# Counted edge groups of a two-layer graph network re-cut from four parts into six, with a longer ring of one-hot tiles

## The chip, the core and the metric

One core of one Trainium2 chip runs the whole kernel in one launch. The metric is device microseconds (us) of one execution. The runs of the kernel before gave 8999.34, 8997.44 and 8995.82 us, a median of 8997.44. One more execution was profiled. It took 9003.28 us, of which 9001.3 us lie between its first and its last instruction.

## The reference, cut to what matters

A graph of 12500 nodes with 128 features and 400000 edges, sorted by destination, passes through a two-hop mean aggregation (the SAGE layer) and then through an equivariant message layer.

```python
def _sage_conv(h, src, dst, W_l, W_r, b, num_nodes):
    msg = h[src]
    agg = jax.ops.segment_sum(msg, dst, num_segments=num_nodes)
    deg = jax.ops.segment_sum(jnp.ones_like(dst, dtype=h.dtype), dst, num_segments=num_nodes)
    agg = agg / jnp.maximum(deg, 1.0)[:, None]
    return agg @ W_l + h @ W_r + b
...
h = jnp.maximum(_layernorm(x, axis=-1), 0.0)
x = x + _L0_gnn_ref(h, edge_index, ...)      # two _sage_conv, a relu between them
h = jnp.maximum(_layernorm(x, axis=-1), 0.0)
x = x + _L1_gnn_ref(h, edge_attr_3, edge_weight, src, dst, 12500, ...)
```

The destinations are drawn as 12500 times the square of a uniform number, so nodes with low numbers have many edges and nodes with high numbers have few. Sources are uniform.

## The kernel before, in words

The 400000 edges are 3125 tiles of 128 edges. A tile's edges stand along the partitions. The sums over edges of both hops are made in two ways.

**Sparse groups.** Five tiles make a group. GpSimd (POOL) gathers the source rows by one indirect transfer per tile (`gather_tiles`, L712), VectorE (DVE) makes a one-hot of 64 destination places (L706), and TensorE (PE) multiplies rows by one-hot (`sum_tiles`, L717) into one bank of PSUM; DVE adds the window to the node table (L730). In the first pass, `first_pass`, ScalarE (ACT) also makes a half-width copy of the one-hot (L1098), PE counts edges with it (L722), and DVE and PE enter the counts in a degree table (L734, L735, L1020). Three slots (`R3`) are used in turn for indices, rows and one-hots: SyncE loads the indices of group p only when group p-3 has been summed, and POOL gathers p when they are there.

**Counted blocks.** The first tiles of the list, with the densest destinations, are not gathered. A block covers up to 128 destination columns and is cut into groups; `Part` gives, for a range of the list, tiles per group, columns of nodes per group (`width`), groups per block, blocks, and how many sparse groups are worked off during the block's counting (`before`) and during its table products (`after`).

```python
PARTS = [Part(5, 6, 21, 3, 8, 4), Part(4, 8, 16, 5, 5, 4), Part(3, 10, 12, 9, 5, 4), Part(2, 10, 12, 24, 3, 3)]
```

That is 315 + 320 + 324 + 576 = 1535 counted tiles in 41 blocks; the other 1590 tiles are 318 sparse groups. For every counted tile DVE makes two f16 one-hots (L986: the source row, 128 wide; L987: source column and node, 100 times `width` wide); PE multiplies them (L1049, two halves per tile) into a pair of PSUM banks that counts edges per source and node; when a group is done ACT copies it to `counts` (`evict`, L1108). Two pairs of banks alternate. When the block is counted, ACT sends `counts` to DRAM (L1119, 3.2 MB) and PE multiplies it with the whole node table (`apply`, L1064, 100 matmuls). ACT takes the sums (L1126), PE turns them into the right columns with the one-hot `merge` (L1079), and DVE adds them to the node table (`keep_block`, L730) and prepares the block's degree entry (L734, L735; PE L1055).

The order on each engine is written out by hand: every engine runs its own loop over blocks (`each_block`), and `shares` spreads the sparse groups over the units. One-hots of counted tiles go into a ring of four (`KR`). DVE, at the start of a block, makes the first group's one-hots, then calls `keep_block` for the block before, which begins with a wait for that block's merge, then goes on.

The second pass (`second_pass`) repeats the products for the second hop. ACT reloads the counts block by block in ten parts (L1395), PE multiplies (L1352), and all 318 sparse groups are gathered, multiplied and added again. The edge lengths and directions of the message layer are worked out in 125 rounds beside it (`squared_norms`, `directions`, `embeddings` on DVE, a square root and an exponential on ACT at L1432 and L1434, transposes on PE at L1374). Blocks go in pairs: each pair carries 15 sparse groups (8 and 7) and 6 rounds, and the last block what is left, 18 groups and 5 rounds.

After each pass, `late_edges` handles edges that lie outside their window. Its loops run at least once. Then follow the message layer over all 3125 tiles and the output.

## Time and profile before

| | us |
|---|---|
| median of three runs | 8997.44 |
| profiled execution | 9003.28 |
| its span | 9001.3 |
| PE busy | 7822.6 (87%) |
| POOL busy | 6402.7 (71%) |
| DVE busy | 4514.7 (50%) |
| ACT busy | 2120.4 (24%) |

The page of the profile gives busy times per engine; a gather on POOL counts as busy only while it is being issued, so POOL's share is lower than the share in which it has work. The stretches of the span are: setup to 107 us; layer norm to 233; the first pass to 2640, with its blocks ending at 2537; an intermediate stage to 2786; the second pass to 4793; an intermediate stage to 4900; message layer and output to 9001. In a row of gathers or matmuls the number behind the bar is the time in which at least one of them ran, then the mean of one in ns, then the engine's idle time ahead of them and what ended it.

### The profile page before, as it was taken

How to read it: one execution, taken by the hardware profiler on the slowest of the kernel's cores; microseconds unless marked ns; L12 is line 12 of the kernel's file. 1: busy time of each engine (PE TensorE's matmuls, PEld its weight loads, DVE VectorE, ACT ScalarE, POOL GpSimd, SP SyncE). 2: the span in 40 equal slices, each digit the busy share in tenths (PEclk: the TensorE clock that was granted, in tenths of full speed). 3: DMA queues.
4: the chain of work that ended last, by engine and by line, in shares of the span. 5: the costliest groups of instructions: out<-in, count | busy, mean ns of one | idle time of the engine just before them, and what ended most of it. 6: DMA issues, size and time to landing. Idle time of an engine off the chain costs nothing. (4 is left out here: it accounts for less than half of the span.)

```text
span 9001.3 us, 156131 instructions
## 1 busy us (share of the span) xinstructions
PE 7822.6 (87%) x44932; PEld 5771.7 (64%) x44932; DVE 4514.7 (50%) x12940; ACT 2120.4 (24%) x3391; POOL 6402.7 (71%) x6520
## 2 busy tenths in 40 slices
PE   3899889898967777777776999999999999999999
PEld 2444445555555455555545788888888888888888
DVE  7666454444422222222224566665666556666663
ACT  3222222333323222222222111111111112111112
POOL 3777777777756777777773677777777777777773
PEclk8899999999978888888886788988888889888888
DMA  4222333333335555555543222222222222222222
GB/s 159 77 88 86 108 91 120 118 117 117 116 97 163 133 135 134 135 134 134 135 121 96 65 58 58 58 58 58 58 58 58 58 58 58 58 58 58 58 58 86
DMA packets 655564, 830.52 MB, mean 92 GB/s; under 512 B 403024, under 2 KB 453921, under 8 KB 649425
## 3 DMA queue, kind: packets, MB, share of 16 engines
q0 software_dynamic: 202080, 414.26, 17.5%
q10 hardware_dynamic: 151834, 300.84, 10.5%
q1 hardware_dynamic: 301526, 114.06, 5.1%
q8 instruction: 43, 0.70, 0.0%
q14 instruction: 81, 0.66, 0.0%
HBM read 620.97 MB, written 207.61 MB: 92 GB/s over the span
## 5 line engine op out<-in xcount | busy, mean ns | idle before, releaser
L712 POOL DMA_INDIRECT arena<-up_tab,edge_i x3125 | 2948.8, 944 | 977.8 <-issue 932.5
L712 POOL DMA_INDIRECT rows<-h_tab,idx x1590 | 1741.8, 1095 | 634.0 <-issue 460.5
L712 POOL DMA_INDIRECT rows<-o_tab,idx x1590 | 1520.7, 956 | 489.8 <-issue 470.2
L1572 PEld LDWEIGHTS psum<-onehot,arena 128*128 128x128 f32 x12500 | 1646.6, 209 | 290.6 <-issue 100.2
L1572 PE MATMUL psum<-onehot,arena 128*128 128x64 f32 x12500 | 1612.7, 289 | 47.0 <-DVE arena L1618 46.7
L717 PE MATMUL psum<-hot,rows 128*128 128x64 f32 x6380 | 982.8, 310 | 727.4 <-DMA rows<-o_tab,idx 314.4
L717 PEld LDWEIGHTS psum<-hot,rows 128*128 128x128 f32 x6380 | 913.7, 223 | 840.4 <-issue 826.9
L1562 PE MATMUL psum<-M,work 128*128 128x256 f32 (+1 forms) x3750 | 1037.0, 422 | 0.0
L1562 PEld LDWEIGHTS psum<-M,work 128*128 128x128 f32 x3750 | 791.9, 226 | 298.1 <-issue 189.9
L1352 PE MATMUL psum<-arena 128*128 128x384 bf16 x4100 | 933.4, 387 | 7.9 <-DMA arena<-count_tab 7.9
L1049 PE MATMUL psum<-key_hot,row_hot 128*128 128x500 f16 (+2 forms) x3070 | 734.5, 359 | 107.6 <-DVE key_hot L987 75.4
L1597 ACT ACTIVATE work<-psum,MB 128x384 f32<-128x384 f32 x625 | 363.2, 581 | 1793.5 <-PE psum L1543 1788.6
L1064 PE MATMUL psum<-arena 128*128 128x385 bf16 x4100 | 757.7, 345 | 0.0
L1643 DVE TENSOR_TENSOR arena<-arena,psum 128x480 f32<-128x480 f32 x625 | 407.1, 651 | 660.3 <-DMA arena<-up_tab,edge_i 659.8
L1352 PEld LDWEIGHTS psum<-arena 128*128 128x128 f16 x4100 | 476.0, 119 | 337.1 <-issue 182.0
L1601 ACT ACTIVATE work<-psum,MB 128x384 f32<-128x384 f32 x625 | 363.2, 581 | 1387.2 <-PE psum L1550 1387.2
L987 DVE TENSOR_SCALAR key_hot<-iota_k,keys 128x1000 f16<-128x1000 f16 (+2 forms) x1535 | 689.8, 449 | 0.0
L1108 ACT ACTIVATE arena<-psum 128x1000 f16<-128x1000 f32 (+2 forms) x539 | 497.8, 942 | 647.6 <-PE psum L1049 645.2
L1543 PE MATMUL psum<-embT,M 40*128 40x128 f32 x3750 | 639.8, 309 | 11.8 <-DMA embT<-emb_tab 11.8
L730 DVE TENSOR_TENSOR arena<-arena,psum 128x64 f32 (+1 forms) x720 | 162.3, 225 | 913.4 <-PE psum L717 501.0
L1550 PE MATMUL psum<-work,M 128*128 128x384 f32 x1250 | 608.1, 573 | 0.7 <-ACT work L1597 0.7
L1064 PEld LDWEIGHTS psum<-arena 128*128 128x128 f16 x4100 | 407.1, 102 | 304.9 <-issue 60.8
(227 smaller groups left out, 8069.3 us busy)
## 6 DMA issues: line engine op xcount, KB each, us to landing
count_tab<-arena ACTq DMA_DIRECT2D x41, 3200.0 KB
arena<-count_tab ACTq DMA_DIRECT2D x410, 320.0 KB
arena<-up_tab,edge_i POOLq DMA_INDIRECT x3125
rows<-h_tab,idx POOLq DMA_INDIRECT x1590
rows<-o_tab,idx POOLq DMA_INDIRECT x1590
root_tab<-slot_c SPq DMA_DIRECT2D x50, 256.0 KB, 2.2
arena<-root_tab SPq DMA_DIRECT2D x50, 256.0 KB, 2.9
emb_tab<-turned ACTq DMA_DIRECT2D x125, 100.0 KB
```

Of the source, the lines that this page charges most:

```text
L712: pool.indirect_dma_start(out=to[:, D * t:D * (t + 1)], out_offset=None, in_=tab, in_offset=bass.IndirectOffsetOnAxis(ap=nodes[:, t:t + 1] ...
L717: last = nc.tensor.matmul(to[:, 0:W], rows[:, D * t:D * (t + 1)], hot[:, t, :], start=(t == 0), stop=(t == T - 1))
L987: nc.vector.tensor_scalar(key_hot[:, k % KR, 0:H * part.width], iota_k[:, 0:H * part.width], keys[:, 0, k:k + 1], None, ALU.is_equal).then ...
L1049: last = nc.tensor.matmul(to[:, i, 0:half], row_hot[:, k % KR, :], key_hot[:, k % KR, half * i:half * (i + 1)], start=(t == 0), stop=(t == ...
L1064: last = nc.tensor.matmul(bank[4][:, 0:HP - 1], counts[:, h, :], parts[:, h, 0:HP - 1], start=(h == 0), stop=(h == H - 1))
L1108: nc.scalar.activation(counts[:, :, part.width * gi:part.width * (gi + 1)].rearrange("p (a h) j -> p a h j", a=2), build[gi % 2][:, :, 0:h ...
L1352: last = nc.tensor.matmul(bank[2 + side][:, 0:3 * D], counts[:, h, :], parts[:, h, 0:3 * D], start=(h == 0), stop=(h == H - 1))
L1543: last = nc.tensor.matmul(psum_1[:, P * j:P * (j + 1)], M0[:, j, :], embT[:, q % S, :], start=True, stop=True)
L1550: nc.tensor.matmul(psum_2, M1[:, :], hidden1, start=True, stop=True).then_inc(pre2, 1)
L1562: last = nc.tensor.matmul(to[:, 2 * D * j:2 * D * j + n], hidden2[:, P * j:P * (j + 1)], M2[:, 0:n], start=False, stop=(j != 0))
L1572: last = nc.tensor.matmul(sums[:, W * half:W * (half + 1)], msgs[:, q % S, MP * t + D * half:MP * t + D * (half + 1)], onehot[:, q % S, t, ...
L1643: nc.vector.tensor_tensor(m[:, :, 2:8:2, :], v_row, y, ALU.mult).then_inc(product_made, 1)
```

## The change

The parts become six, with two tiles or one tile per group behind tile 635, and narrower columns. There are 1610 counted tiles in 45 blocks and 303 sparse groups. The ring of one-hots is sized by columns, 8100 of them: 13, 10, 11, 9, 13 and 11 tiles in the six parts. `keep_block` moves from the first group to the group `settled(part)`, and the merge one-hot moves with it. In the second pass a pair of blocks carries 12 sparse groups and 5 rounds, and the last block has 39 groups and 15 rounds; since two rounds can now follow each other without a product between them, `embed` first closes the open round. The setup's table of keys is laid out as two tables, places in the arena are moved, and the base table of `late_edges` goes to the arena.

```diff
-PARTS = [Part(5, 6, 21, 3, 8, 4), Part(4, 8, 16, 5, 5, 4), Part(3, 10, 12, 9, 5, 4), Part(2, 10, 12, 24, 3, 3)]
+PARTS = [Part(5, 6, 21, 3, 6, 3), Part(4, 8, 16, 5, 5, 4), Part(2, 7, 18, 9, 4, 2), Part(2, 9, 14, 12, 4, 2), Part(1, 6, 21, 9, 4, 2), Part(1, 7, 18, 7, 4, 2)]
...
-KR = 4
+KEYS = 8100
...
-    key_tab = table("key_tab", [P, 2, DT])
+    key_tab = table("key_tab", [2, P, DT])
...
-                    act.dma_start(key_tab, rel_c[:, 0:2 * DT].rearrange("p (a n) -> p a n", a=2)).then_inc(tables_out, 16)
+                    act.dma_start(key_tab[0], rel_c[:, 0:DT]).then_inc(tables_out, 16)
+                    act.dma_start(key_tab[1], key_rows).then_inc(tables_out, 16)
...
-            late_base, late_at = tile("late_base", [P, GROUPS]), tile("late_at", [1, GROUPS], I32)
+            late_base, late_at = arena[:, spare:spare + GROUPS], arena[0:1, spare + 700:spare + 700 + GROUPS].bitcast(I32)
...
+        def ahead_of(part):
+
+            return KEYS // (H * part.width)
+
+        def sparse_before(part, group):
+
+            return group * part.before // part.groups
+
+        def settled(part):
+            return min(part.groups - 3, -(-ahead_of(part) // part.tiles))
+
+        def key_of(key_hot, part, k):
+            n = H * part.width
+            return key_hot[:, k % ahead_of(part) * n:(k % ahead_of(part) + 1) * n]
...
-                                    if k >= KR:
-                                        dve.wait_ge(tile_used, c + (k - KR + 1))
+                                    if k >= ahead:
+                                        dve.wait_ge(tile_used, c + (k - ahead + 1))
                                     elif begun(b) and k == 0:
                                         dve.wait_ge(tile_used, c)
...
-                                if gi == 0 and begun(b):
-                                    keep_block(b - 1, p - 1)
-                                if gi == 1:
+                                if gi == settled(part):
                                     if begun(b):
-                                        dve.wait_ge(merged, b)
-                                        dve.sem_inc(dve_waited, 1)
+                                        keep_block(b - 1, p + (sparse_before(part, gi) - 1))
                                     nc.vector.tensor_scalar(merge[:, :], iota_b[:, :], block_off[:, ds(b, 1)], None, ALU.is_equal).then_inc(merge_made, 1)
...
-                                if gi == 1 and begun(b):
+                                if gi == settled(part) + 1 and begun(b):
                                     pe.wait_ge(block_hots_made, b)
...
-                PAIR, ROUNDS, LAST = 15, 6, DB - 1
-                EACH = (8, 7)
+                PAIR, ROUNDS, LAST = 12, 5, DB - 1
+                EACH, ROUNDS_EACH = (6, 6), (3, 2)
...
+                            def close_rounds():
+                                for e in open_round:
+                                    directions(e0 + e)
+                                    embeddings(e0 + e)
+                                open_round.clear()
...
                             def embed(e):
+                                close_rounds()
                                 squared_norms(e0 + e)
                                 squared_offsets(e0 + e)
                                 open_round.append(e)
```

## Rows read from the trace of the kernel before

**Rows 1.** Stages: length, then PE, PEld, DVE, ACT, POOL busy; PE clock, DMA share, GB/s.

```profile
233.00:519.00 286.00, 248.75 (x1527) 140.88 (x1528) 193.14 (x822) 58.38 (x103) 221.74 (x187) 0.91 0.27 80
519.00:877.00 358.00, 327.23 (x1897) 172.67 (x1896) 222.74 (x883) 87.79 (x130) 261.02 (x225) 0.95 0.30 89
877.00:1444.00 567.00, 486.44 (x2909) 281.42 (x2908) 294.79 (x1087) 146.13 (x198) 434.22 (x405) 0.93 0.33 100
1444.00:2537.00 1093.00, 982.69 (x6023) 574.44 (x6021) 526.84 (x1964) 350.45 (x456) 771.39 (x720) 0.96 0.37 116
2537.00:2640.00 103.00, 39.61 (x217) 35.07 (x217) 21.38 (x83) 5.24 (x12) 58.39 (x61) 0.52 0.18 44
...
2786.00:4793.00 2007.00, 1476.23 (x8130) 1018.80 (x8130) 553.42 (x1965) 507.06 (x788) 1520.47 (x1590) 0.82 0.51 131
```

**Rows 2.** Gathers on POOL, one line for each stage of rows 1, same order.

```profile
L712 POOL DMA_INDIRECT rows<-h_tab,idx x187 | 221.8, 1186 | 65.6 <-issue 56.0 <-DMA idx<-in_edge_cols 9.6
...
L712 POOL DMA_INDIRECT rows<-h_tab,idx x225 | 261.5, 1162 | 97.2 <-issue 65.5 <-DMA idx<-in_edge_cols 31.7
...
L712 POOL DMA_INDIRECT rows<-h_tab,idx x405 | 435.5, 1075 | 133.1 <-issue 118.5 <-DMA idx<-in_edge_cols 14.6
...
L712 POOL DMA_INDIRECT rows<-h_tab,idx x720 | 772.0, 1072 | 321.9 <-issue 205.6 <-DMA idx<-in_edge_cols 116.4
...
L712 POOL DMA_INDIRECT rows<-h_tab,idx x56 | 53.8, 961 | 17.1 <-issue 15.8 <-DMA idx<-in_edge_cols 1.2
...
L712 POOL DMA_INDIRECT rows<-o_tab,idx x1590 | 1520.7, 956 | 489.8 <-issue 470.2 <-DMA idx<-in_edge_cols 19.7
```

**Rows 3.** Matmuls and copies grouped by form; stages 1444:2537 (three), 519:877 (one), 233:519 (two).

```profile
L1064 PE MATMUL psum<-arena 128*128 128x385 bf16 x2400 | 430.8, 339 | 0.0
L1049 PE MATMUL psum<-key_hot,row_hot 128*128 128x500 f16 x1151 | 296.0, 388 | 69.8 <-DVE key_hot L987 50.4 <-ACT arena L1108 16.8
L1108 ACT ACTIVATE arena<-psum 128x1000 f16<-128x1000 f32 x288 | 279.5, 1006 | 219.1 <-PE psum L1049 217.3 <-issue 0.4
...
L1049 PE MATMUL psum<-key_hot,row_hot 128*128 128x400 f16 x639 | 148.8, 334 | 7.8 <-DVE key_hot L987 5.6
...
L1049 PE MATMUL psum<-key_hot,row_hot 128*128 128x300 f16 x630 | 124.9, 309 | 12.6 <-DVE key_hot L987 5.5 <-issue 0.4
L1108 ACT ACTIVATE arena<-psum 128x600 f16<-128x600 f32 x63 | 42.5, 675 | 138.4 <-PE psum L1049 138.4
```

**Rows 4.** Start of one block (PE by time), and DVE's wait there, stage 1444:2537.

```profile
1722.39 1.14 PE L1049 MATMUL psum<-key_hot,row_hot 128*128 128x500 f16 x4 [1.90 <-DVE key_hot L987]
...
DVE arena L730 <- PE psum L1079: 131.2, 24, 5.6
```

**Rows 5.** A gather by time, and one-hots by time in a wide and a narrow part.

```profile
1727.42 4.69 POOL L712 DMA_INDIRECT rows<-h_tab,idx  x1 [0.30 <-issue]
...
1729.09 0.24 DVE L986 TENSOR_SCALAR row_hot<-iota_k,keys 128x128 f16<-128x128 f16 x1
...
1729.65 0.24 DVE L986 TENSOR_SCALAR row_hot<-iota_k,keys 128x128 f16<-128x128 f16 x1
...
270.07 0.24 DVE L986 TENSOR_SCALAR row_hot<-iota_k,keys 128x128 f16<-128x128 f16 x1
...
270.52 0.24 DVE L986 TENSOR_SCALAR row_hot<-iota_k,keys 128x128 f16<-128x128 f16 x1
```

**Rows 6.** Second pass, stage 2786:4793: PE's groups, and one wait of DVE's.

```profile
L1352 PE MATMUL psum<-arena 128*128 128x384 bf16 x4100 | 933.4, 387 | 7.9 <-DMA arena<-count_tab 7.9
L717 PE MATMUL psum<-hot,rows 128*128 128x64 f32 x3170 | 519.3, 324 | 528.5 <-DMA rows<-o_tab,idx 310.5 <-DVE hot L706 196.3 <-issue 21.5
L1374 PE MATMUL psum<-ident,embs 128*40 128x128 f32 x620 | 96.3, 290 | 0.0
...
DVE lens L1275 <- ACT lens L1432: 674.3, 119, 10.8
```

**Rows 7.** Setup on DVE by time: one part's share.

```profile
48.86 1.26 DVE L360 TENSOR_TENSOR arena<-arena,iota_w 1x1080 f32<-1x1080 f32 x1
```

More of the change, by code:

```diff
@@ L186, in program @@
             late_c = wide[1][:, 0:C]
-            narrow_i = [arena[:, 7400 + 1600 * i:7400 + 1600 * i + DT].bitcast(I32) for i in range(2)]
-            high = arena[:, 10600:10600 + DT]
-            group_first, group_limit, block_first = arena[:, 0:DG], arena[:, 600:600 + DG], arena[:, 1200:1200 + DB]
-            node_row = arena[0:1, 2100:2100 + DB * BW]
-            nodes = arena[:, 1250:1250 + DB]
-            nodes_i = [arena[:, 1300 + 50 * i:1300 + 50 * i + DB].bitcast(I32) for i in range(2)]
-            least_r, base_r, limit_r = (arena[0:GP, 1400 + 30 * i:1400 + 30 * i + ST] for i in range(3))
-            least_ri = arena[0:GP, 1500:1500 + ST].bitcast(I32)
-            most = arena[0:GP, 1530:1533]
-            first5, most5, late5, last5, diff5 = (arena[0:GP, 1540 + 10 * i:1540 + 10 * i + S] for i in range(5))
-            bounds = arena[0:1, 1600:1603]
-            group_row = arena[0:1, 1610:1610 + 0 + 400]
-            sparse_n = [arena[0:W, 7400 + 400 * i:7400 + 400 * i + SG] for i in range(3)]
-            group_p3 = arena[0:GP, 1650:1650 + S].bitcast(I32)
+            narrow_i = [arena[:, 8100 + 1650 * i:8100 + 1650 * i + DT].bitcast(I32) for i in range(2)]
+            high, key_rows = wide[2][:, 0:DT], arena[:, AG + 3200 * 7 + DT:AG + 3200 * 7 + 2 * DT]
+            group_first, group_limit, block_first = arena[:, 0:DG], arena[:, 850:850 + DG], arena[:, 1700:1700 + DB]
+            node_row = arena[0:1, 2300:2300 + DB * BW]
+            nodes = arena[:, 1750:1750 + DB]
+            nodes_i = [arena[:, 1800 + 50 * i:1800 + 50 * i + DB].bitcast(I32) for i in range(2)]
+            least_r, base_r, limit_r = (arena[0:GP, 1900 + 30 * i:1900 + 30 * i + ST] for i in range(3))
+            least_ri = arena[0:GP, 2000:2000 + ST].bitcast(I32)
+            most = arena[0:GP, 2030:2033]
+            first5, most5, late5, last5, diff5 = (arena[0:GP, 2040 + 10 * i:2040 + 10 * i + S] for i in range(5))
+            bounds = arena[0:1, 2100:2103]
+            sparse_n = [arena[0:W, 8100 + 400 * i:8100 + 400 * i + SG] for i in range(3)]
+            group_p3 = arena[0:GP, 2150:2150 + S].bitcast(I32)
             OUT1 = [(WOA, 64, 0, 0), (WOB, 0, 1, 1), (WOB, 64, 1, 2)]
@@ L390, in _ @@
                     vec.scalar_tensor_tensor(out=rel_c[:, 0:DT], in0=out_c[:, 0:DT], scalar=4096.0, in1=rel_c[:, 0:DT], op0=ALU.mult, op1=ALU.add)
-                    then(vec.tensor_copy(rel_c[:, DT:2 * DT], a))
+                    then(vec.tensor_copy(key_rows, a))
                     dve.sem_inc(tabled, 1)
@@ L863, in first_pass @@
                 keys = tile("keys", [P, 2, most_tiles])
-                key_hot, row_hot = tile("key_hot", [P, KR, most_keys], F16), tile("row_hot", [P, KR, P], F16)
+                most_ahead = max(ahead_of(p) for p in PARTS)
+                key_hot, row_hot = tile("key_hot", [P, KEYS], F16), tile("row_hot", [P, most_ahead, P], F16)
                 iota_k, iota_b = tile("iota_k", [P, most_keys], F16), tile("iota_b", [P, BW])
@@ L975, in body @@
                             dve.wait_ge(keys_in, b * 16 + 16)
+                            ahead = ahead_of(part)
                             def make(gi):
@@ L1322, in body @@
                             parts_steps(apply, n, sparse, rounds, embed)
-                            for e in open_round:
-                                directions(e0 + e)
-                                embeddings(e0 + e)
+                            close_rounds()
                         each_pair(dve, body)
```

19 lines of the change are left out of this document (8 added, 11 removed).

## The prediction

> **What bounds the kernel now.** I read the stages first [rows 1], then the gathers stage by stage [rows 2], then PE's groups [rows 3, 6], then single stretches by time [rows 4, 5]. In the first pass the reader is to see two engines near their limit at once: PE is busy for 86 to 91% of the four block stages, and POOL has nearly no time in which it waits for anything but its own next issue. POOL waits for an index load for only 9.6, 31.7, 14.6 and 116.4 us in these stages [rows 2]. In the second pass PE is busy for 74% and POOL waits for indices for 19.7 of 2007 us [rows 1, 2]: that pass is POOL's, at (1520.7 + 470.2) / 1590 = 1.252 us per gather, 1.262 with the waits.
>
> So a price in POOL time comes first. A gather away from the counted tiles takes 961 ns (956 in the second pass) [rows 2]. In the block stages its mean is 1186, 1162, 1075 and 1072 ns. The surplus divided by the counted tiles made there is (1186 - 961) x 187 / 315 = 0.134 us, then 0.141, 0.143 and 0.139 us. It is a cost per counted tile, nearly the same whatever the width: DVE's one-hots hold POOL up. The issue time is (56.0 + 65.5 + 118.5 + 205.6) / 1537 = 0.290 us per gather. POOL's need in the first pass is therefore 1.251 us per gather and 0.14 us per counted tile: 1590 x 1.251 + 1535 x 0.14 = 2204 us. The five stages last 2407 us [rows 1]; the difference is the 173.5 us of waits for indices and some 33 us at the end (103 less 56 x 1.251), for landing, last sums and the one turn for late edges.
>
> **The change part by part.**
>
> *Fewer gathers, second pass.* 75 gathers leave this pass: 75 x 1.252 = 94 us, if POOL stays the bound. PE's need must be checked, since four blocks come in. It is 1476 us busy [rows 1] and 196.3 us of waits for DVE's one-hots behind the 125 rounds [rows 6], which is 81.6 us per pair of blocks (20.5 pairs), against 94.8 for POOL's 75 gathers. A pair loses three sparse groups at 519.3 / 317 = 1.64 us and one round at 96.3 / 124 + 196.3 / 124 = 2.36 us, and comes to 74.3 us, against 60 x 1.264 = 75.8 us for POOL. That looks like a tie, but 0.82 was the granted clock in this stage against 0.96 where PE was 90% busy [rows 1], and the products took 933.4 / 4100 = 0.228 us each here and 430.8 / 2400 = 0.180 there [rows 3, 6]. When PE idles less I expect the product price to fall to about 0.19, so some 67 us per pair. POOL stays the bound with more waits, twice the present 20 us: a gain of 75 us. The ends are 94 and, with PE at its present clock and a tie, about 16 (in the rivals). The last block takes 39 sparse groups and 15 rounds; it is not short of PE, and DVE waits 674.3 / 119 = 5.7 us for ACT in a round [rows 6], and by my estimate as much again for the rest of the round's chain, while three slots of rows are 3 x 6.3 = 19 us of POOL's work, so I cost it at nothing; without that cover each of five double rounds could cost 5 us.
>
> *Fewer gathers, more counted tiles, first pass: POOL.* 1515 x 1.251 + 1610 x 0.14 = 2120 us, 84 less than before.
>
> The row on the surplus deserves a warning: one gather took 4.69 us while DVE made eight tiles without a pause [rows 5], five times its usual length. The Trainium skill, SBUF — State Buffer, section "Who interferes with whom", says that GpSimd is shut out of the port pair it shares with DVE for the whole of a DVE instruction in a two-port mode, not just slowed. The one long gather agrees with that, the mean of 0.14 us out of the 0.45 to 0.55 us that a tile takes DVE [rows 5] says that most gathers slip through. By the measured mean the 75 added tiles cost POOL 10 us; if every one-hot shut POOL out it would be 0.5 us for each of 1610 tiles, which is a rival below.
>
> *PE.* A block's need before is 982.69 / 24 = 40.9 us in the two-tile stage, 486.4 / 9 = 54.0, 327.2 / 5 = 65.4 and 248.7 / 3 = 82.9 in the others [rows 1]. Count matmuls are 296.0 / 1151 = 0.257, 148.8 / 639 = 0.233 and 124.9 / 630 = 0.198 us at 500, 400 and 300 columns [rows 3]; between them 450 columns give 0.245 and 350 give 0.216. Exchanging the count matmuls of the two-tile block (48 x 0.257 = 12.3) gives, for the new blocks of six sparse groups: two tiles, nine columns, 42.3 us; two tiles, seven columns, 44.1; one tile, six columns, 36.9; one tile, seven columns, 36.4. POOL's need in the same blocks is 30 x 1.251 plus 0.14 per tile: 41.5, 42.6, 40.5, 40.0 us.
>
> *What stands above the greater need.* Before, the period is 1093 / 24 = 45.5 us where PE and POOL need 40.9 each, so 4.6 above; 63.0 against POOL's 61.4, 1.6 above; 71.6 against 65.4, 6.2 above; 95.3 against 92.7 (62 gathers a block), 2.6 above. Where the two tie, each makes the other wait through the three slots.
>
> *The longer ring and the moved keep_block.* Before, DVE made one group and stood at the merge for 131.2 us in 24 blocks; PE then waited 1.90 us for its third tile in the block shown [rows 4], 50.4 us in all [rows 3]. The wait for the merge now comes when PE is already counting, so nobody waits behind it. How far DVE gets is limited by its own order: the next block's first sparse step waits for the old block's last sparse sum, so 13, 10, 10, 8, 6 and 5 tiles are ready in the six parts, 3 to 6 us of DVE work that lies beside the products. SP's load of the next keys still stands ahead of the next index loads, behind the last tile of a block, which comes no later. The gain is 50.4 / 24 = 2.1 us a block; I take 2.5 us above the greater need in two-tile blocks and keep 1.6 in one-tile blocks, where POOL leads by 3.6. With four tiles by eight the count phase followed DVE, and ten tiles ahead at 0.5 us, less what POOL then lacks, take 3 us: 68.5. With five by six, three sparse groups leave PE at 2.0 us each: 76.9 + 2.5 = 79.4.
>
> *ACT.* More groups mean more copies: 788 against 539. A copy is 0.675 us at 600 columns and 1.006 at 1000 [rows 3]. A block of 21 single tiles needs 21 x 0.675 = 14.2 us of ACT in a count phase in which PE needs 8.3 + 4 x 2.0 = 16.3; hidden, but with 2 us left only. Without that cover it would cost up to 2 us in 16 blocks.
>
> *Sum of the first pass.* 3 x 79.4 + 6 for the start, 5 x 68.5, 9 x 46.6, 12 x 44.8, 9 x 42.1, 7 x 41.6, and a tail of 9 sparse groups instead of 12, 103 - 15 x 1.251 = 84 us: 2298 us, 109 less than 2407.
>
> *Setup.* Two more parts: about eight small DVE instructions each, the longest like the 1.26 us of [rows 7], under 4 us together, on the path. Free at best, 6 at worst. The second key store lies beside DVE's next work; the arena places cost nothing, since no wait is added. The message layer and the output are as they were.
>
> *Sum.* -109 - 75 + 4 = -180 us against the profiled execution's 9003.3: 8823. The median shown lies 5.8 lower, so 8817 us; I say **8815**.
>
> **The rivals.**
>
> *Both passes reach POOL's need.* PE's prices for narrow tiles are taken from rows with idle in them, so the tie may not exist. The first pass then is 2120 plus 33 at its end plus some 25 us of waits, 229 less, the second 94 less: 8680. For it: the stage of three tiles per group ran within 1.6 us of POOL's need. Against it: PE at 90%.
>
> *PE keeps the second pass.* The clock does not recover, since PE still waits for one-hots at each round. A pair is 74.3 plus 2 x 2.5 us: 22 x 79.3 + 195 x 1.262 = 1991 us, only 16 less. 8875. For it: 196.3 us of waits for one-hots; against it: 310.5 us of waits for rows that must vanish first [rows 6].
>
> *The one-hots are not ahead in time.* The change would then not do what its words say: DVE reaches the next block only after its last sparse steps, and what stands above the need stays as it was, 4.6 us in the new parts. The four added blocks use up what the gathers gave: 245 + 358 + 438 + 563 + 406 + 312 + 84 = 2406, no gain in the first pass. 8925. For it: a late index load made DVE wait here, and DVE's order of sparse steps is not changed. Against it: with two sparse groups after the counting, DVE is free from the middle of the products on.
>
> *Slower: DVE shuts POOL out.* Longer runs of one-hots without a pause, at the beginning of each block, while POOL must fill three slots. At 0.5 us a tile POOL needs 1895 + 805 = 2700 us, with a surplus of 140 and 33 at the end about 2873, 466 more; 9390 in all. It decides from 0.26 us a tile on, where the first pass alone loses what the second gains. The rule of the Trainium skill named above, taken for every one-hot, leads here. Against it: in the stage with five tiles per group DVE makes 20 tiles at a stretch, broken by sparse steps alone, and its surplus is the lowest, 0.134 us.
>
> **How the numbers follow.** Forecast 0.50 (its own range 8760 to 8855); POOL's need reached 0.14; PE keeps the second pass 0.16; one-hots late 0.13; POOL shut out 0.04; other outcomes, near these, 0.03. The range 8700 to 8920 holds the forecast, the third case and parts of the second and fourth. A measurement of this kernel tells about 0.2%, 18 us, from no change. Only the shut-out case and the worst of the late case pass it upward: faster 0.94, same 0.02, slower 0.04.
>
> Late edges would be dear, as their loops run per window and group. I worked out from the reference's drawn destinations that no edge leaves its window: the largest offsets in the six parts are 4, 7, 6, 7, 5 and 5, below the widths, and no block spans over 100 columns.
>
> **What would show it.** Right: in the second pass POOL at 1.27 us per gather and 1515 of them, PE's clock above 0.9 there; in the first pass no wait of L1049 for L987 at a block's start, DVE's wait for the merge near zero, blocks of one tile near 42 us. Wrong: gathers of over 1.15 us mean in the new stages (DVE shuts POOL out), waits of L717 for one-hots above 250 us in the second pass (PE keeps it), waits of L1049 for ACT's copies above 2 us a block (copies too many), or more than five gathers of late edges.

## The result and the profile after

The changed kernel takes 8958.33 us (median of 7 runs, 8930.52 to 8972.44) where the kernel before takes 8999.22 beside it: a ratio of 0.9949, interval 0.9936 to 0.9963. It is faster, by 41 us and not by 180, and lies 38 us above the range. The profiled execution took 8943.62 us; its span is 8941.6.

First the stages of the changed kernel. They are its six parts in order, the tail of the first pass, and the second pass; the columns are those of [rows 1].

```profile
238.00:506.00 268.00, 225.16 (x1383) 134.54 (x1384) 182.68 (x789) 54.87 (x94) 214.30 (x144) 0.89 0.25 74
506.00:875.00 369.00, 323.26 (x1897) 179.61 (x1895) 222.63 (x883) 88.23 (x130) 291.02 (x224) 0.92 0.28 86
875.00:1303.00 428.00, 376.98 (x2476) 235.54 (x2475) 236.12 (x957) 158.01 (x225) 315.81 (x274) 0.96 0.35 112
1303.00:1832.00 529.00, 487.41 (x3111) 295.99 (x3110) 292.10 (x1077) 199.82 (x252) 369.91 (x359) 0.97 0.38 120
1832.00:2259.00 427.00, 386.59 (x2201) 237.48 (x2199) 165.51 (x682) 144.12 (x252) 281.91 (x273) 0.79 0.35 112
2259.00:2592.00 333.00, 304.38 (x1679) 186.69 (x1677) 120.48 (x478) 122.08 (x175) 211.23 (x210) 0.77 0.35 111
2592.00:2680.00 88.00, 37.26 (x199) 33.02 (x197) 20.73 (x80) 7.94 (x15) 42.65 (x45) 0.54 0.23 64
2817.00:4730.00 1913.00, 1408.85 (x8404) 976.90 (x8404) 543.82 (x1943) 507.80 (x790) 1448.33 (x1515) 0.86 0.55 142
```

Divide each length by its number of blocks and set it beside the forecast:

| part | blocks | forecast us a block | measured | off in all |
|---|---|---|---|---|
| five tiles, 6 columns | 3 | 81.4 (with the start) | 89.3 | +24 |
| four tiles, 8 columns | 5 | 68.5 | 73.8 | +26 |
| two tiles, 7 columns | 9 | 46.6 | 47.6 | +9 |
| two tiles, 9 columns | 12 | 44.8 | 44.1 | -9 |
| one tile, 6 columns | 9 | 42.1 | 47.4 | +48 |
| one tile, 7 columns | 7 | 41.6 | 47.6 | +42 |

The blocks end 140 us later than forecast. From the first gather to the last, the first pass takes 2424.1 us against 2398.0 before: it lost 26 where 109 were to be won. The second pass takes 1938.4 against 2033.0 and won 94.6 where 75 were forecast; the setup costs 5 us (4 forecast). So two places are to be explained: the first two parts, which come *before* the new tile sizes and hold the same tiles as before, and the one-tile blocks, whose granted clock is 0.79 and 0.77 against 0.96 and 0.97 in the two-tile parts.

The gathers of the first two parts and of the first one-tile part:

```profile
L712 POOL DMA_INDIRECT rows<-h_tab,idx x144 | 214.8, 1491 | 55.1 <-issue 42.0 <-DMA idx<-in_edge_cols 13.0
...
L712 POOL DMA_INDIRECT rows<-h_tab,idx x224 | 291.7, 1302 | 78.3 <-issue 65.4 <-DMA idx<-in_edge_cols 12.9
...
L712 POOL DMA_INDIRECT rows<-h_tab,idx x273 | 282.3, 1034 | 144.9 <-issue 76.2 <-DMA idx<-in_edge_cols 68.7
```

The means were 1186 and 1162 ns in the first two [rows 2]. Per counted tile the surplus is now (1491 - 961) x 144 / 315 = 0.242 us and (1302 - 961) x 224 / 320 = 0.239, where 0.134 and 0.141 stood. The timeline of POOL and DVE in a block of the first part shows it:

```profile
338.20 6.82 POOL L712 DMA_INDIRECT rows<-h_tab,idx  x1 [0.30 <-issue]
345.32 0.94 POOL L712 DMA_INDIRECT rows<-h_tab,idx  x1 [0.31 <-issue]
346.57 1.12 POOL L712 DMA_INDIRECT rows<-h_tab,idx  x1 [0.30 <-issue]
347.99 7.27 POOL L712 DMA_INDIRECT rows<-h_tab,idx  x1 [0.30 <-issue]
```

```profile
338.11 0.24 DVE L1003 TENSOR_SCALAR row_hot<-iota_k,keys 128x128 f16<-128x128 f16 x1
338.27 0.36 DVE L1004 TENSOR_SCALAR key_hot<-iota_k,keys 128x600 f16<-128x600 f16 x1
...
344.54 0.36 DVE L1004 TENSOR_SCALAR key_hot<-iota_k,keys 128x600 f16<-128x600 f16 x1
344.82 0.54 DVE L706 SCALAR_TENSOR_TENSOR hot<-idx,sparse_base,iota_w 128x320 f32<-128x320 int32 x1
345.29 0.14 DVE L971 COPY seen<-psum 64x1 f32<-64x1 f32 x1
```

From 338.11 DVE writes fifteen tiles without a pause; the gather that was begun at 338.20 ends at 345.02, as the sparse steps come. The next run begins at 346.05; a gather begun at 346.57 gets through in 1.12 us, and the one after it is held for 7.27 us. In the kernel before, the ring of four lets DVE be at most four tiles ahead of PE, and the gathers of the same stretch were short:

```profile
346.39 1.32 POOL L712 DMA_INDIRECT rows<-h_tab,idx  x1 [2.75 <-DMA idx<-in_edge_cols]
348.02 1.71 POOL L712 DMA_INDIRECT rows<-h_tab,idx  x1 [0.30 <-issue]
350.04 1.55 POOL L712 DMA_INDIRECT rows<-h_tab,idx  x1 [0.30 <-issue]
351.89 1.53 POOL L712 DMA_INDIRECT rows<-h_tab,idx  x1 [0.30 <-issue]
```

DVE's first and last one-hot of a run of fifteen tiles in that stretch, also of the kernel before:

```profile
341.64 0.24 DVE L986 TENSOR_SCALAR row_hot<-iota_k,keys 128x128 f16<-128x128 f16 x1
...
348.07 0.38 DVE L987 TENSOR_SCALAR key_hot<-iota_k,keys 128x600 f16<-128x600 f16 x1
```

So DVE's pace is not what differs: 0.45 us a tile in both kernels, with no pause between tiles in either stretch. What differs is how far DVE may be ahead, and how many gathers are held. Of the gathers in the first two parts, 15 of 412 took over 2.5 us before (67 us in all) and 30 of 367 now (171 us).

Now one-tile blocks. PE by time, from the end of one block to the products of the next (xN: matmuls merged into one row):

```profile
2018.20 1.33 PE L717 MATMUL psum<-hot,rows 128*128 128x64 f32 x10
...
2020.38 0.68 PE L1063 MATMUL psum<-key_hot,row_hot 128*128 128x300 f16 x4
2021.90 0.42 PE L1063 MATMUL psum<-key_hot,row_hot 128*128 128x300 f16 x2 [0.84 <-DVE key_hot L1004]
...
2031.36 1.18 PE L1063 MATMUL psum<-key_hot,row_hot 128*128 128x300 f16 x4
2032.98 1.22 PE L1063 MATMUL psum<-key_hot,row_hot 128*128 128x300 f16 x4 [0.44 <-ACT arena L1122]
...
2035.53 2.40 PE L717 MATMUL psum<-hot,rows 128*128 128x64 f32 x10
...
2044.76 11.01 PE L1078 MATMUL psum<-arena 128*128 128x385 bf16 x50
...
2057.35 8.43 PE L1078 MATMUL psum<-arena 128*128 128x385 bf16 x50
```

After some 10 us of two or four matmuls between short waits, the same work takes nearly twice as long: four count matmuls 1.18 us instead of 0.68, the sums of a group 2.40 instead of 1.33. That is the lower of the clock's two levels (1.2 instead of 2.4 GHz), and it lasts into the first products (11.01 us instead of 8.43). The wait of 0.84 us is put down to DVE, but DVE and ACT say otherwise:

```profile
2013.92 0.36 DVE L1004 TENSOR_SCALAR key_hot<-iota_k,keys 128x600 f16<-128x600 f16 x1
2014.20 0.54 DVE L706 SCALAR_TENSOR_TENSOR hot<-idx,sparse_base,iota_w 128x320 f32<-128x320 int32 x1
2019.74 0.15 DVE L971 COPY seen<-psum 64x1 f32<-64x1 f32 x1 [5.00 <-PE psum L1034]
```

```profile
2020.99 3.97 ACT L1122 ACTIVATE arena<-psum 128x600 f16<-128x600 f32 x6 [2.44 <-PE psum L1063]
2024.86 0.46 ACT L1112 ACTIVATE hot_half<-hot 128x320 f16<-128x320 f32 x1
```

DVE had six tiles ready at 2014.28 (the last of them is shown). PE used two, one for each pair of banks, and then stood until ACT had copied the first (begun at 2020.99, 0.66 us each). Between two sparse groups five or six tiles come in a row; PE counts one in 0.36 us, and ACT copies one in 0.66. Only two copies, one per pair of banks, can be left for the time of the sparse sums.

### The profile page after: what moved, and what is told of

Its sections match the earlier page's. It is cut to its first block and busy times, and to the rows that moved or that the text cites. A ratio compares the mean times of both kernels' runs of the same rounds, so it can differ in the third digit from the quotient of the medians.

```text
span 8941.6 us, 157673 instructions
## 1 busy us (share of the span) xinstructions
PE 7814.8 (87%) x45544; PEld 5835.4 (65%) x45544; DVE 4489.9 (50%) x13025; ACT 2245.6 (25%) x3633; POOL 6308.3 (71%) x6370
## 5 line engine op out<-in xcount | busy, mean ns | idle before, releaser
L712 POOL DMA_INDIRECT rows<-h_tab,idx x1515 | 1718.5, 1134 | 683.2 <-issue 426.9
L712 POOL DMA_INDIRECT rows<-o_tab,idx x1515 | 1448.3, 956 | 467.1 <-issue 440.3
L1588 PE MATMUL psum<-onehot,arena 128*128 128x64 f32 x12500 | 1617.7, 290 | 38.2 <-DVE arena L1634 38.0
L717 PE MATMUL psum<-hot,rows 128*128 128x64 f32 x6080 | 933.2, 309 | 643.9 <-DMA rows<-o_tab,idx 310.3
L717 PEld LDWEIGHTS psum<-hot,rows 128*128 128x128 f32 x6080 | 860.7, 221 | 727.9 <-issue 714.0
L1368 PE MATMUL psum<-arena 128*128 128x384 bf16 x4500 | 921.1, 362 | 7.6 <-DMA arena<-count_tab 7.6
L1078 PE MATMUL psum<-arena 128*128 128x385 bf16 x4500 | 829.1, 346 | 0.0
L1063 PE MATMUL psum<-key_hot,row_hot 128*128 128x300 f16 (+3 forms) x3220 | 696.7, 344 | 135.3 <-ACT arena L1122 78.7
L1122 ACT ACTIVATE arena<-psum 128x700 f16<-128x700 f32 (+3 forms) x788 | 630.6, 836 | 591.9 <-PE psum L1063 577.9
L1368 PEld LDWEIGHTS psum<-arena 128*128 128x128 f16 x4500 | 490.6, 112 | 341.1 <-issue 134.4
L1078 PEld LDWEIGHTS psum<-arena 128*128 128x128 f16 x4500 | 453.0, 103 | 342.9 <-issue 73.5
L1004 DVE TENSOR_SCALAR key_hot<-iota_k,keys 128x600 f16<-128x600 f16 (+3 forms) x1610 | 661.7, 411 | 0.0
L1063 PEld LDWEIGHTS psum<-key_hot,row_hot 128*128 128x128 f16 x3220 | 271.0, 101 | 489.2 <-issue 375.3
```

The lines of the kernel that those rows point to most:

```text
L712: pool.indirect_dma_start(out=to[:, D * t:D * (t + 1)], out_offset=None, in_=tab, in_offset=bass.IndirectOffsetOnAxis(ap=nodes[:, t:t + 1] ...
L717: last = nc.tensor.matmul(to[:, 0:W], rows[:, D * t:D * (t + 1)], hot[:, t, :], start=(t == 0), stop=(t == T - 1))
L1004: nc.vector.tensor_scalar(key_of(key_hot, part, k), iota_k[:, 0:H * part.width], keys[:, 0, k:k + 1], None, ALU.is_equal).then_inc(tile_ma ...
L1063: last = nc.tensor.matmul(to[:, i, 0:half], row_hot[:, k % ahead_of(part), :], key_of(key_hot, part, k)[:, half * i:half * (i + 1)], start ...
L1078: last = nc.tensor.matmul(bank[4][:, 0:HP - 1], counts[:, h, :], parts[:, h, 0:HP - 1], start=(h == 0), stop=(h == H - 1))
L1122: nc.scalar.activation(counts[:, :, part.width * gi:part.width * (gi + 1)].rearrange("p (a h) j -> p a h j", a=2), build[gi % 2][:, :, 0:h ...
```

## The experiments

The ratios are to the kernel before, with the interval of three rounds; the changed kernel stands at 0.9949. Theory A: in the first two parts the ring no longer holds DVE back, and POOL is shut out. Theory B: in the one-tile blocks short gaps lower PE's clock.

**Ring of four in the first two parts.**

```diff
-            return KEYS // (H * part.width)
+            return 4 if part.tiles >= 4 else KEYS // (H * part.width)
```

> The changed kernel with a ring of four one-hot tiles in the first two parts (five and four tiles per group); the other parts keep the long ring. Theory A (DVE, no longer paused by the ring, shuts POOL's gathers out): gathers in the first two stages fall from a mean of 1491 and 1302 ns to about 1190 and 1165, blocks from 89.1 and 73.8 us to about 84 and 70, the whole 30 us shorter than the changed kernel, ratio to the kernel before about 0.992. Rival (the fewer sparse groups or PE set these blocks): gathers may get shorter, blocks do not, ratio stays at 0.995.

Ratio 0.9881 (0.9858 to 0.9903), 8896.31 us. The first two stages and their gathers:

```profile
238.00:480.00 242.00, 223.66 (x1383) 118.93 (x1384) 181.47 (x778) 54.97 (x94) 172.52 (x140) 0.97 0.27 81
480.00:824.00 344.00, 318.08 (x1894) 169.51 (x1892) 226.88 (x894) 87.79 (x130) 242.32 (x224) 0.97 0.30 93
```

```profile
L712 POOL DMA_INDIRECT rows<-h_tab,idx x140 | 173.0, 1236 | 70.7 <-issue 39.6 <-DMA idx<-in_edge_cols 31.1
...
L712 POOL DMA_INDIRECT rows<-h_tab,idx x224 | 242.8, 1084 | 101.9 <-issue 65.7 <-DMA idx<-in_edge_cols 36.1
```

The blocks fall to 80.7 and 68.8 us, which is what the prediction had for them (81.4 and 68.5), the gathers to 1236 and 1084 ns. 51 us come back, all that these parts were off. Gathers over 2.5 us fall to 6 of 363. PE's clock there rises too, from 0.89 and 0.92 to 0.97, but PE is busy for nearly as long (223.66 and 318.08 us against 225.16 and 323.26), so the clock accounts for 7 of the 51 us at most.

**All slots, but paced.** The same could come from fewer slots, or from `keep_block`, which the shorter ring moves from group 3 to group 1. Here both stay, the ring keeps its slots and DVE may use all of them ahead of the block's start; once the block runs it waits as if there were four.

```diff
-                                        dve.wait_ge(tile_used, c + (k - ahead + 1))
+                                        dve.wait_ge(tile_used, c + (k - (4 if part.tiles >= 4 else ahead) + 1))
```

> The changed kernel with all its ring slots, but in the first two parts DVE, once past the first ringful of a block, waits until it is at most four tiles ahead of PE. If DVE's pauses are what lets POOL through (theory A in its narrow form), gathers of the first two stages come to 1150 to 1300 and 1080 to 1200 ns and the blocks to about 82 and 70 us, ratio 0.989 to 0.991. If the long run at the block's start does the damage, gathers stay above 1350 and 1250 ns, blocks at 87 and 73 us, ratio 0.994 or more.

Ratio 0.9893 (0.9876 to 0.991); the two parts take 81.4 and 71.4 us a block, the gathers 1242 and 1161 ns. So it is the limit on DVE's lead, and not the number of slots or the place of `keep_block`, that lets POOL through. How a limit does that while DVE writes its tiles at the same pace stays open. The effect is well clear of the spread between kernels: the two parts together take 586 to 600 us in the ten kernels of this document with the ring of four, 601 with this pacing, and 637 to 655 in the three with the long ring and the same groups.

**The ring alone**, with the parts, groups and rounds of before.

```diff
-PARTS = [Part(5, 6, 21, 3, 6, 3), Part(4, 8, 16, 5, 5, 4), Part(2, 7, 18, 9, 4, 2), ...]
+PARTS = [Part(5, 6, 21, 3, 8, 4), Part(4, 8, 16, 5, 5, 4), Part(3, 10, 12, 9, 5, 4), Part(2, 10, 12, 24, 3, 3)]
```

> The long ring and the moved keep_block alone, with the four parts, the sparse groups and the rounds of the kernel before. Theory A: gathers in the first two stages above 1300 ns, their eight blocks not shorter than before (95 and 71.6 us); in the two-tile stage the wait of PE for the third tile goes, 1 to 2 us less a block; the whole between 0 and 40 us shorter, ratio 0.996 to 1.000. Rival (the longer ring is a gain everywhere, the loss lies with the parts): all four stages shorter, 80 us or more, ratio 0.991 or less.

Ratio 1.0047 (1.0031 to 1.0064): slower, and by more than expected. The blocks of five tiles rise from 95.2 to 102.1 us with gathers of 1319 ns, those of three tiles from 63.0 to 65.6. The blocks of four tiles did not follow (71.7 us, gathers 1185 ns, where over 1300 were expected), so a long lead does not hold the gathers up everywhere alike. The two-tile blocks went from 45.6 to 44.4: this is what looking ahead gives by itself, 1.2 us a block where I had taken 2.1.

**The parts alone**, with the ring of four and `keep_block` in the first group, as before.

```diff
-            return KEYS // (H * part.width)
+            return 4
...
-                                if gi == settled(part):
+                                if gi == 0 and begun(b):
```

> The new parts, sparse groups and rounds alone, with the ring of four and keep_block at the first group as in the kernel before. Theories A and B: gathers in the first two stages at 1190 and 1165 ns; second pass 95 us shorter as in the changed kernel; one-tile blocks at 48 us or more with the clock below 0.85; two-tile blocks 1 to 2 us longer than in the changed kernel; ratio 0.993 to 1.000. Rival (the long ring is what makes one-tile blocks slow): one-tile blocks at 43 us or less, ratio 0.985 or less.

Ratio 0.9968 (0.9956 to 0.9979). The first two parts are back at 80.6 and 68.9 us, the one-tile blocks at 51.4 and 51.1, clock 0.73. Without the longer ring and the moved `keep_block` the one-tile blocks are 4 us worse, so the two help there. The two-tile blocks, expected to be 1 to 2 us longer, take 47.6 and 44.7 us, against 47.6 and 44.1 in the changed kernel.

**A filler in the one-tile blocks.** Two matmuls after each counted tile, into columns of a bank that nothing reads; only PE's time and clock change.

```diff
                                     last.then_inc(tile_used, 1)
+                                    if part.tiles == 1:
+                                        for _ in range(2):
+                                            nc.tensor.matmul(table_bank[:, BW:BW + 300], iota_k[:, 0:P], iota_k[:, 0:300], start=False, stop=False)
```

> The changed kernel with two added matmuls of 300 columns after each counted tile of the one-tile parts, on constant data into unused columns of PSUM; nothing reads them. Theory B (PE idles behind ACT's copies in short gaps, its clock falls to half and stays low into the products): granted clock in the one-tile stages from 0.79 and 0.77 to over 0.93, their blocks from 47.6 us to about 43, 70 us less in all, ratio about 0.987, in spite of 672 added matmuls. Rival (ACT's copies, or the index loads behind three slots, set these blocks whatever the clock): the clock rises, the blocks stay above 46 us, ratio 0.994 or more.

Ratio 0.9905 (0.9879 to 0.9931), 8903.05 us. The one-tile stages:

```profile
1838.00:2236.00 398.00, 366.85 (x2585) 240.50 (x2584) 165.78 (x683) 144.20 (x252) 292.27 (x273) 0.99 0.38 120
2236.00:2547.00 311.00, 282.90 (x1925) 181.79 (x1922) 118.95 (x478) 120.10 (x175) 221.54 (x211) 0.97 0.38 119
```

42 more matmuls a block, and PE is busy for less: 366.85 us instead of 386.59. The clock is 0.99 and 0.97, the blocks take 44.2 and 44.4 us instead of 47.4 and 47.6, some 51 us in all. Theory B holds, though 43 us a block had been expected. (The added matmuls are 2 x 315 = 630, not 672 as the expectation has it.)

**One filler instead of two**, on top of the short ring.

> The kernel with the ring of four in the first two parts and one extra matmul of 300 columns after each counted tile of the one-tile blocks instead of two. If any matmul into the gap does it, the clock stays above 0.9 and the blocks come to 43 to 44 us, a little under the 44.6 with two, since 20 matmuls fewer are issued, ratio 0.983. If the gap must be filled nearly whole, the clock is between 0.8 and 0.9 and the blocks between 45 and 47 us, ratio 0.986.

Ratio 0.9829 (0.9809 to 0.9849), 8857.05 us. With one filler the clock is 0.96 in both stages:

```profile
1781.00:2184.00 403.00, 359.23 (x2400) 226.93 (x2399) 166.12 (x682) 144.28 (x252) 287.79 (x272) 0.96 0.37 119
2184.00:2497.00 313.00, 273.15 (x1799) 171.41 (x1799) 120.60 (x478) 120.11 (x175) 215.41 (x210) 0.96 0.37 118
```

The blocks take 44.8 and 44.7 us, as with two. Matmuls overlap in the rows, so the 54.5 us that the fillers cover cannot simply be taken off. PE's other matmuls cover 343.6 us by themselves, 38.2 us a block, where they took 43.0 in the changed kernel.

**Short ring and two fillers together.**

> The ring of four in the first two parts and the two added matmuls per counted tile of the one-tile parts, together. If A and B are two separate causes their gains add (each took 50 to 60 us off the changed kernel): first stages as with the short ring alone (80 and 69 us a block), one-tile blocks as with the filler alone (44.3 us), ratio 0.982 to 0.985. If they share a cause (POOL's lateness carried on into the later blocks), the sum is less: ratio 0.987 or more.

Ratio 0.9843 (0.9827 to 0.986), 8860.76 us. The gains add: the causes are two.

**Copies shared with DVE**, to take the copies from ACT: in the one-tile parts DVE copies every odd group, three groups late, in its order.

```diff
+                                if part.tiles == 1:
+                                    for x in range(gi - 3, part.groups if gi == part.groups - 1 else gi - 2):
+                                        if x % 2 and x > 0:
+                                            dve.wait_ge(tile_used, c + (x + 1))
...
+                                            nc.vector.tensor_copy(*copy_of(part, x)).then_inc(by_dve, 1)
```

> Ring of four in the first two parts; in the one-tile parts DVE copies every other group's counts out of PSUM, ACT the rest, and no matmul is added. If ACT's copies are what PE idles behind (theory B), the clock in the one-tile stages rises above 0.9 and their blocks fall from 47.9 to 43 to 45 us, ratio 0.982 to 0.986. Rival (any group this short leaves gaps, by the turn-around between PE and the copying engine): the clock stays below 0.85 and the blocks at 47 us or more, ratio 0.988 or more.

Ratio 0.9979 (0.997 to 0.9989), a miss: the one-tile blocks took 53.0 and 51.3 us at a clock of 0.74. DVE's copies (0.78 us) stand in its order behind the sparse steps, and PE waited for both engines: in one stage 29.1 us for DVE's copies and 23.8 for ACT's. It said nothing on whether ACT's copies make the gaps.

**Half copies.** A direct test, on top of the short ring: in the one-tile blocks ACT copies half the columns and leaves the other counts out, so a copy takes 421 ns at 300 columns. With the short ring alone these blocks take 48.0 and 47.8 us, PE is busy for 43.8 us of them, and the clock is 0.77 and 0.76.

```diff
+                                n = H // 4 if part.tiles == 1 else H // 2
...
-                                    build[gi % 2][:, :, 0:half].rearrange("p a (h j) -> p a h j", j=part.width), ACT.Copy).then_inc(evicted, 1)
+                                    build[gi % 2][:, :, 0:half].rearrange("p a (h j) -> p a h j", j=part.width)[:, :, 0:n], ACT.Copy).then_inc(evicted, 1)
```

> The kernel with the ring of four in the first two parts, and in the one-tile blocks ACT copies only half of each group's counts (300 or 350 columns instead of 600 or 700), so the counts of these blocks are wrong; everything else runs as there. If ACT's copies make the gaps in which the granted clock falls, the one-tile blocks come to 43 to 45 us from 48 at a clock above 0.9, as with the two extra matmuls, and the ratio to the kernel before to about 0.982. If DVE's one-hots or the turn-around of short groups make them, the blocks stay at 46 to 48 us and the ratio at 0.986 to 0.988.

Ratio 0.9904 (0.9888 to 0.9921). The ratio is nearer to the rival's, but neither theory had the rest: the clock rises to 0.88 and PE is busy for only 340.67 / 9 = 37.9 us a block, yet the block grows to 48.8.

```profile
1801.50:2241.00 439.50, 340.67 (x2205) 215.79 (x2203) 164.85 (x682) 98.18 (x252) 283.38 (x270) 0.88 0.34 109
```

```profile
L717 PE MATMUL psum<-hot,rows 128*128 128x64 f32 x540 | 80.8, 303 | 69.1 <-DMA rows<-h_tab,idx 69.0
```

```profile
L712 POOL DMA_INDIRECT rows<-h_tab,idx x270 | 283.4, 1050 | 155.2 <-DMA idx<-in_edge_cols 82.5 <-issue 72.7
```

PE waits 7.7 us a block for rows and POOL 9.2 us for index loads, which wait for free slots. Four sparse groups are summed in a counting that has become short, ahead of POOL; the two in the products then free the three slots too slowly, and POOL stands.

**Half keys.** The opposite part: full copies, and DVE writes half of each key one-hot in these blocks.

```diff
+                                    m = H * part.width // (2 if part.tiles == 1 else 1)
-                                    nc.vector.tensor_scalar(key_of(key_hot, part, k), iota_k[:, 0:H * part.width], keys[:, 0, k:k + 1],
+                                    nc.vector.tensor_scalar(key_of(key_hot, part, k)[:, 0:m], iota_k[:, 0:m], keys[:, 0, k:k + 1],
```

> The same kernel with full copies, and in the one-tile blocks DVE writes only the first half of each key one-hot (300 or 350 columns), so the counts of these blocks are wrong. If ACT's copies make the gaps, the blocks stay at 47 to 48 us and the clock below 0.85; if DVE's one-hots make them, they come to 43 to 45 us at a clock above 0.9, ratio about 0.982. Half of the gain from each would mean that the gaps are of both, ratio near 0.985 in both kernels.

Ratio 0.9889 (0.9873 to 0.9906), blocks of 47.1 and 47.7 us at clocks of 0.80 and 0.76. Cheaper one-hots take 1 us at most off a block and leave PE's busy time at 383.97 / 9 = 42.7 us; shorter copies took it from 43.8 to 37.9. So what costs PE its clock is, for the most part, the length of the copies. The waits do not go with it: ahead of the count matmuls of nine blocks they fell only from 37.9 us to 29.6, and those put down to ACT not at all (22.2 and 24.0). How short a wait must be for the clock to stay, no run here shows.

**An even split** of the six sparse groups in the four last parts, three with the counting and three with the products: in the half-copy kernel, in the one-filler kernel, and alone.

```diff
-Part(2, 7, 18, 9, 4, 2), Part(2, 9, 14, 12, 4, 2), Part(1, 6, 21, 9, 4, 2), Part(1, 7, 18, 7, 4, 2)]
+Part(2, 7, 18, 9, 3, 3), Part(2, 9, 14, 12, 3, 3), Part(1, 6, 21, 9, 3, 3), Part(1, 7, 18, 7, 3, 3)]
```

> The kernel with half copies in the one-tile blocks (their counts are wrong) and the ring of four in the first two parts, with the even split. There the blocks took 48.9 us although PE was busy for 37.8 of them, and PE waited 7.7 us a block for rows while POOL waited 9.2 us for indices. If the uneven split is why, both waits go and the one-tile blocks come to 42 to 43.5 us, ratio about 0.977; if it is something else in the loop of indices, gathers and sums, they stay above 46 us, ratio 0.986.

Ratio 0.9798 (0.9782 to 0.9814). The one-tile stages come to 43.6 and 42.5 us a block, from 48.8:

```profile
1765.00:2157.80 392.80, 339.67 (x2208) 210.97 (x2206) 166.91 (x682) 99.93 (x252) 291.62 (x274) 0.93 0.39 122
2157.80:2455.50 297.70, 261.55 (x1675) 161.11 (x1672) 119.90 (x476) 78.41 (x175) 225.38 (x212) 0.94 0.40 125
```

The uneven split was the bound there. From first gather to last the first pass now takes 2289 us, 109 less than the 2398.0 of before. That is the gain predicted for the first pass, by luck and with half the counts of the one-tile blocks left out. In the kernel with the filler and full copies, though:

> The kernel with the ring of four in the first two parts and one extra matmul per counted tile in the one-tile blocks; in the four last parts three sparse groups go with the counting and three with the products, instead of four and two. Theory C: four groups summed within the short counting run ahead of POOL, so PE waits for rows there, and with two in the products the three slots stay full, so POOL waits for index loads. Then PE's waits for rows and POOL's for indices shrink together, the blocks fall from 47.8, 43.3, 44.7 and 44.8 us to about 44.5, 42, 42.5 and 42.5, and the first pass from 2329 to about 2250 us, ratio near 0.974. Rival: three sparse groups in the products only move the waits there (one-hots of the next block come later, since DVE is at the sparse steps): blocks unchanged within 0.5 us, ratio 0.983.

Ratio 0.9831 (0.9814 to 0.9848), 8846.99 us: no gain over the one-filler kernel. The rival holds here, and theory C falls for this kernel: over the nine blocks of six columns POOL waits 36.7 us for indices, where it was 37.0 with the split of four and two, and PE 18.1 us for rows, where it was 16.6. The blocks stay at 44.8 and 45.8 us.

> The changed kernel with the even split alone. Theory C: the two-tile blocks gain 2 to 3 and 1 to 1.5 us, since both engines wait for each other there; the one-tile blocks gain little, since PE at its low clock is their bound (it waits 1.5 us in nine blocks for rows): 47 us. The first pass loses 30 to 50 us, ratio to the kernel before 0.989 to 0.992. Rival: no gain, ratio 0.995.

Ratio 0.9912 (0.9896 to 0.9929), within what was expected. The two-tile blocks gained 1.0 and 0.3 us, less than expected, the one-tile blocks 1.4 and 0.6, more than expected, at clocks of 0.85 and 0.80. The first two parts took 90.9 and 76.5 us here, 18 us more than in the changed kernel, so the first pass was 9 us shorter (2415.0 against 2424.1) and not 30 to 50.

**Two-tile groups** in place of the one-tile blocks: 1595 counted tiles in 41 blocks, with the short ring.

```diff
-... Part(2, 7, 18, 9, 4, 2), Part(2, 9, 14, 12, 4, 2), Part(1, 6, 21, 9, 4, 2), Part(1, 7, 18, 7, 4, 2)]
+... Part(2, 7, 18, 9, 5, 4), Part(2, 9, 14, 15, 4, 2), Part(2, 10, 12, 9, 4, 2)]
```

> Ring of four in the first two parts; the sixteen one-tile blocks are replaced by three more blocks of two tiles and nine columns and nine of two tiles and ten columns (1595 counted tiles, 41 blocks, 306 sparse groups; the two-tile, seven-column blocks carry five and four sparse groups; the second pass has 15 groups and 6 rounds a pair). Theory B: no stage of the first pass below a clock of 0.9, two-tile blocks at 44 to 45 us, first pass about 2290 us against 2383 with the short ring alone, second pass about 8 us less than 1938, ratio 0.976 to 0.981. Rival (POOL's gathers bound the first pass, whatever the blocks): 306 groups take as long as 303, first pass 2370 us or more, ratio 0.986 or more.

Ratio 0.9863 (0.9846 to 0.9879), not told apart from the short ring alone and less than expected; the blocks of seven columns with nine sparse groups took 65.2 us at a clock of 0.85, and the two-tile blocks in place of the one-tile ones 45.4 and 46.5 us. The second pass was 14 us longer than in the changed kernel (1952.8 us), where 8 us less had been expected.

Of the versions that leave no counts out, the two with one filler stand lowest, 0.9829 and 0.9831; a measurement of this kernel tells them apart neither from each other nor from the 0.9843 with two fillers.

## Why the prediction was wrong, step by step

- **Second pass: right mechanism, mis-sized.** 75 gathers left, and POOL stayed the bound with 26.8 us of waits for indices. The gain was the upper end, 94.6 us; I had taken off 20 for a near tie. PE's products came to 921.1 / 4500 = 0.205 us, between the 0.228 of before and the 0.19 I expected, and the waits for one-hots, on which the rival rested, did not grow (187.0 us against 196.3 [rows 6]). The granted clock rose to 0.86, not above 0.9.

```profile
L1368 PE MATMUL psum<-arena 128*128 128x384 bf16 x4500 | 921.1, 362 | 7.6 <-DMA arena<-count_tab 7.6
L717 PE MATMUL psum<-hot,rows 128*128 128x64 f32 x3020 | 452.5, 305 | 496.6 <-DMA rows<-o_tab,idx 306.7 <-DVE hot L706 187.0 <-DVE arena L730 2.6
```

- **POOL's price of 0.14 us per counted tile: the step that failed first.** I took it as a constant because four stages agreed on it. In all of them the ring of four kept DVE within four tiles of PE, and the change removed just that. It became 0.24 us in the two first parts, and cost 51 us. The shut-out that I held as a rival with a chance of 0.04, at 0.5 us a tile, came about at half that price in 8 of 45 blocks, close below its deciding point of 0.26. My reason against it ("20 tiles at a stretch, broken by sparse steps alone") was true of the rows, where fifteen tiles stand without a pause and the gathers beside them are short, but it was no evidence for a lead of 10 or 13 tiles. Nor is the price fixed by the lead alone: with leads of 9 to 13 it is 0.08 to 0.17 in the narrow parts.

- **One-tile blocks: PE's need was taken at full clock.** I forecast 36.9 us and measured 386.59 / 9 = 43.0. The price of 0.198 us a matmul came from a stage of 0.91 [rows 1, 3]. "ACT's copies are hidden, with 2 us left" is the sentence that failed, and it failed by its form: I compared sums over a whole counting, where the cover ends after two groups, one for each pair of banks. The sum was short besides: it left out ACT's four half-width copies of one-hots, 0.46 us each, with which ACT's 14.2 us become 16.0 against PE's 16.3. The waits are small (19.7 us for ACT in nine blocks, 22.8 in seven, so 2.2 and 3.3 a block, above the 2 us that the prediction named as a sign); what costs is the clock behind them. With half copies and the even split, at a clock of 0.93 and without fillers, the same matmuls take 339.67 / 9 = 37.7 us, near my 36.9; so the work was priced about right, and some 5 us a block were lost to slow matmuls. A filler gives back 3 us a block in time.

- **What stands above the greater need: mis-sized in one-tile blocks.** With a filler the blocks still take 44.7 us against 42 forecast. PE is busy for 39.9 there, filler included; the rest is waits for copies, rows and one-hots, and 1.6 us above the greater need was too little. The split of four and two sparse groups, which the prediction did not look at, cost 5 to 6 us a block in the kernel with half copies, but nothing in the one with the filler. How these 2.7 us divide among the filler's own time, the copies and the rows stays open.

- **The lookahead: smaller than 2.1 us.** Alone it gave 1.2 us a block in the two-tile blocks of before; in those of the changed kernel it is worth 0.0 and 0.6 us, by the run with the parts alone. No wait for the merge is left on DVE in the narrow parts, as expected; but at a block's start PE now waits 0.84 us for the first copy, where it waited 1.90 us for a one-hot [rows 4].

- **Two-tile parts, setup, tail: near** within 1 us a block, 1 us and 5 us.

The Trainium skill, SBUF — State Buffer, section "Who interferes with whom", states the lock for one instruction: GpSimd is blocked for as long as a DVE instruction in a two-port mode runs. The runs agree that one-hots hold gathers up, and show that with one-hots back to back, none over 0.37 us, a gather can be held for 7.27 us, while beside one-hots just as close, but at most four tiles ahead of PE, gathers took 1.32 and 1.55 us.

The Trainium skill, TensorE: Matmul & The Clock Gate, section "A second HAM failure mode: psum-queue depth-cycling", says that PE, cycling through PSUM banks and idle for moments between groups, can swing between its two clock levels. The one-tile blocks agree: 0.79 as they are, 0.96 with one filler matmul a tile.

## What to carry to other kernels

A price read as a mean holds as long as the limits under which it was read: before a limit on one engine's lead is removed, ask who was living on it, and here that was POOL, behind DVE. A copy out of PSUM is hidden only as far as the number of banks reaches, so compare it with the matmuls between two of its waits and not with a whole stage. Short waits of a nearly full PE are to be priced at what they do to its clock: here, with waits for copies of 2 to 3 us a block, PE was busy for 43.0 us with work that takes it about 38 at the higher clock.

## What was not expected of the hardware

Adding matmuls made PE's busy time shorter: 366.85 us with 378 more of them in nine blocks, against 386.59 without (two fillers a tile). And shortening a copy made the block longer (48.8 against 48.0 us) though PE's busy time fell by 5.9 us, since the order of sums against three slots then became the bound. And one-hots written at the same pace, 0.45 us a tile without a pause, held a gather for about 7 us in the changed kernel and let gathers pass in 1.32 and 1.55 us in the kernel before.
